# New slot lists for a two-layer cross-attention kernel: where maxima, first rows, loads and stores stand

### What does this kernel compute?

```python
x = x + attention0(layernorm(x), ctx, mask)   # 16 heads of 32; q, k, v from weights with biases
x = x + ffn0(layernorm(x))                    # rows quantised to 8 bits, ternary weight
x = x + attention1(layernorm(x), ctx)         # 16 heads of 64; q, k, v and an output product
x = x + ffn1(layernorm(x))                    # real(ifft(fft(x) @ w_freq)) + bias
```

### What was edited?

Only the lists and places change, and two sets. Fills, units, rows, biases, loads, weight maxima and splits are named in other slots, both in the repeated lists and in those of start and end. The unit X 6 joins those whose low halves GpSimd makes; the first pair of rows of layer norm 0 leaves GpSimd's set, so ScalarE makes their float32 copy. The clearing of the probability buffers moves ahead of the slots. The diff, cut to the repeated lists, part of the start's and end's lists, the sets, the last stores and VectorE's and GpSimd's first steps:

```diff
@@ -46,18 +46,18 @@
 
 NS = 18
 
-FILLS = [[("Z", "f", 0), ("Z", "f", 1)],
-         [("Z", "f", 2), ("Z", "f", 3)],
+FILLS = [[("Z", "f", 0), ("Z", "f", 1), ("Z", "f", 2)],
+         [("Z", "f", 3)],
          [("Y", "pv", 4), ("Y", "pv", 5), ("Y", "pv", 6), ("Y", "pv", 7)],
          [],
          [("Z", "out", 0)],
-         [("Z", "out", 1), ("X", "pv", 0)],
-         [("X", "pv", 1)],
-         [("Z", "out", 2), ("Z", "out", 3)],
-         [("Y", "q", 0), ("Y", "q", 1), ("Y", "q", 2), ("Y", "q", 3)],
+         [("Z", "out", 1)],
+         [("X", "pv", 0), ("X", "pv", 1)],
+         [],
+         [("Z", "out", 2), ("Z", "out", 3), ("Y", "q", 0), ("Y", "q", 1), ("Y", "q", 2), ("X", "pv", 2), ("Y", "q", 3)],
          [("Y", "q", 4)],
-         [("Y", "q", 5), ("X", "pv", 2)],
-         [("X", "pv", 3), ("Y", "q", 6), ("Y", "q", 7)],
+         [("Y", "q", 5), ("X", "pv", 3)],
+         [("Y", "q", 6), ("Y", "q", 7)],
          [("X", "f", 0)],
          [("X", "f", 1), ("W", "q", 0)],
          [("W", "q", 1), ("W", "q", 2)],
...
-             (-1, 0): [("S", "s", 2, 0), ("S", "s", 3, 0), ("S", "k0", 0, 0), ("S", "k0", 1, 0), ("S", "k0", 2, 0), ("S", "k0", 3, 0)],
-             (-1, 4): [("S", "k0", 4, 0), ("S", "k0", 5, 0), ("S", "k0", 6, 0)], (-1, 5): [("S", "k0", 7, 0)],
-             (-1, 8): [("S", "v0", 0, 0), ("S", "v0", 1, 0)], (-1, 9): [("S", "v0", 2, 0)],
-             (-1, 10): [("S", "v0", 3, 0), ("S", "v0", 4, 0), ("S", "t", 0, 0)], (-1, 11): [("S", "s", 4, 0)],
+OWN_FILLS = {(-1, 0): [("S", "s", 2, 0)],
+             (-1, 1): [("S", "k0", 0, 0), ("S", "k0", 1, 0), ("S", "k0", 2, 0), ("S", "k0", 3, 0)],
+             (-1, 2): [("S", "k0", 4, 0), ("S", "s", 3, 0)], (-1, 4): [("S", "k0", 5, 0)], (-1, 5): [("S", "k0", 6, 0)],
+             (-1, 6): [("S", "k0", 7, 0)], (-1, 8): [("S", "v0", 0, 0), ("S", "v0", 1, 0)],
+             (-1, 9): [("S", "v0", 2, 0), ("S", "t", 0, 0), ("S", "t", 1, 0)], (-1, 10): [("S", "v0", 3, 0)],
...
-             (8, 13): [("Y", "q", 7, 7)], (9, 1): [("Y", "pv", 0, 7), ("Y", "pv", 1, 7)],
-             (9, 2): [("Y", "pv", 2, 7), ("Y", "pv", 3, 7)],
-             (9, 3): [("Y", "pv", 4, 7), ("Y", "pv", 5, 7), ("Y", "pv", 6, 7), ("Y", "pv", 7, 7)],
-             (9, 4): [("Z", "out", 0, 7), ("Z", "out", 1, 7), ("Z", "out", 2, 7), ("Z", "out", 3, 7)],
-             (9, 5): [("Z", "f", 0, 6)], (9, 9): [("Z", "f", 1, 6)], (9, 11): [("Z", "f", 2, 6)],
-             (9, 13): [("Z", "f", 3, 6)], (9, 14): [("Z", "f", 0, 7)], (10, 1): [("Z", "f", 1, 7)],
-             (10, 4): [("Z", "f", 2, 7)], (10, 6): [("Z", "f", 3, 7)]}
+             (8, 8): [("Y", "q", 2, 7), ("Y", "q", 3, 7)], (8, 9): [("Y", "q", 4, 7)], (8, 12): [("Y", "q", 5, 7)],
+             (8, 13): [("Y", "q", 6, 7)], (8, 14): [("Y", "q", 7, 7)], (9, 0): [("Z", "f", 0, 6), ("Z", "f", 1, 6)],
+             (9, 2): [("Y", "pv", 0, 7), ("Y", "pv", 1, 7), ("Y", "pv", 2, 7), ("Y", "pv", 3, 7), ("Y", "pv", 4, 7), ("Y", "pv", 5, 7)],
+             (9, 3): [("Y", "pv", 6, 7), ("Y", "pv", 7, 7)], (9, 13): [("Z", "out", 0, 7)],
+             (9, 14): [("Z", "out", 1, 7), ("Z", "out", 2, 7)], (9, 17): [("Z", "out", 3, 7), ("Z", "f", 2, 6)],
+             (10, 3): [("Z", "f", 3, 6)], (10, 7): [("Z", "f", 0, 7), ("Z", "f", 1, 7)], (10, 12): [("Z", "f", 2, 7)],
+             (10, 16): [("Z", "f", 3, 7)]}
...
@@ -199,11 +201,11 @@
 LN0_STATS = 8
 HEADWISE = {("X", 0), ("X", 2), ("X", 4), ("X", 6), ("X", 7), ("Y", 1), ("Y", 3), ("Y", 4), ("Y", 6)}
 ROWS_BY_DVE = set()
-ROWS_BY_POOL = {(0, 0), (2, 0), (2, 2), (3, 0), (3, 2)}
-LOW_BY_POOL = {("X", 1), ("X", 4), ("X", 5), ("X", 7), ("Y", 0), ("Y", 1)}
-APPLY = {4: [(2, 2)], 7: [(1, 0)], 9: [(3, 0)], 10: [(0, 0)], 11: [(0, 2)], 13: [(1, 2)], 15: [(3, 2)], 17: [(2, 0)]}
-LOWER = {5: [(2, 2)], 7: [(1, 0)], 9: [(3, 0)], 10: [(0, 0)], 11: [(0, 2)], 13: [(1, 2)], 16: [(3, 2)], 17: [(2, 0)]}
-BIAS = {9: [(3, 0)], 11: [(1, 0)], 15: [(1, 2)], 16: [(2, 2)], 17: [(2, 0), (3, 2)]}
+ROWS_BY_POOL = {(2, 0), (2, 2), (3, 0), (3, 2)}
+LOW_BY_POOL = {("X", 1), ("X", 4), ("X", 5), ("X", 6), ("X", 7), ("Y", 0), ("Y", 1)}
+APPLY = {6: [(2, 2)], 7: [(1, 0)], 9: [(3, 0)], 10: [(0, 0)], 11: [(0, 2)], 13: [(1, 2)], 15: [(3, 2)], 17: [(2, 0)]}
+LOWER = {6: [(2, 2)], 7: [(1, 0)], 9: [(3, 0)], 10: [(0, 0)], 11: [(0, 2)], 13: [(1, 2)], 16: [(3, 2)], 17: [(2, 0)]}
+BIAS = {9: [(3, 0), (1, 0)], 15: [(1, 2)], 16: [(2, 2)], 17: [(3, 2), (2, 0)]}
 
...
-                if (i, s) == (10, 4):
+                if (i, s) == (10, 13):
                     store_last(0)
+                if (i, s) == (10, 14):
+                    store(5)
+                if (i, s) == (10, 16):
+                    store_last(1)
+                if (i, s) == (11, 0):
+                    store_last(2)
                 if (i, s) == (11, 1):
-                    store(5)
+                    store(6)
                 if (i, s) == (11, 2):
-                    store_last(1)
-                    store_last(2)
-                    store(6)
                     store_last(3)
...
             clear(mrow[:, :, :])
+            clear_probs()
 
             for g, (i, s) in enumerate(SLOTS):
                 if unit_at(g - 1):
                     normalise(*unit_at(g - 1))
                 for use in FOLDS[g]:
                     fold(use)
-                if (i, s) == (-1, 12):
+                if (i, s) == (-1, 2):
                     rstd_of(0, 0, NT, 0)
+                    bias_row("WV0", vb0, brow[:, 0:D], F_BV0, 0)
+                if (i, s) == (-1, 5):
                     first_rows(FIRST_ROWS[0])
-                    bias_row("WV0", vb0, brow[:, 0:D], F_BV0, 0)
-                if (i, s) == (-1, 13):
+                if (i, s) == (-1, 8):
                     first_rows(FIRST_ROWS[1])
-                if (i, s) == (-1, 17):
-                    clear_probs()
-                if (i, s) == (0, 15):
+                if (i, s) == (0, 16):
                     bias_row("WV1", vb1[0], brow[:, D:2 * D], F_BV1, 1)
+                if (i, s) == (0, 17):
                     bias_row("WV1", vb1[1], brow[:, 2 * D:3 * D], F_BV1, 2)
...
             first_maxima()
+            ln0(0)
             scaling("WK0")
             split_low("CTX")
-            split_low("WK0")
-            ln0(0)
             maximum("WQ0", wq0_in)
-            maximum("WV0", wv0_in)
-            with_bias("WV0", 1, vb0[0:1, :])
 
             for g, (i, s) in enumerate(SLOTS):
                 if (i, s) == (-1, 0):
+                    maximum("WV0", wv0_in)
+                    with_bias("WV0", 1, vb0[0:1, :])
+                    split_low("WK0")
+                if (i, s) == (-1, 2):
+                    maximum("WF", wf_in, 0, 8)
+                    split_low("WV0")
+                    rows_low(*FIRST_ROWS[0])
                     with_bias("WQ0", 1, k["bq0"][:, :])
                 if (i, s) == (-1, 3):
-                    maximum("WF", wf_in, 0, 8)
-                if (i, s) == (-1, 4):
-                    split_low("WV0")
-                    rows_low(*FIRST_ROWS[0])
+                    maximum("WF", wf_in, 1, 8)
+                if (i, s) == (-1, 7):
+                    ternary()
+                    joined_maximum("WF", 2)
+                    rows_low(*FIRST_ROWS[1])
+                if (i, s) == (-1, 10):
                     maximum("WK1", wk1_in, 0, 1)
-                if (i, s) == (-1, 7):
-                    maximum("WF", wf_in, 1, 8)
-                if (i, s) == (-1, 9):
-                    rows_low(*FIRST_ROWS[1])
-                    ternary()
                 if (i, s) == (-1, 11):
-                    joined_maximum("WF", 2)
                     split_low("WQ0")
-                if (i, s) == (-1, 12):
+                    mask_rows()
+                if (i, s) == (-1, 13):
                     factor(F_PV0, S_CTX, S_WV0, 1.0 / PS)
-                    mask_rows()
+                if (i, s) == (-1, 14):
                     small_factors()
...
```

More of the change, by code:

```diff
@@ L99 @@
 OWN = (-1, 0, 1, 7, 8, 9, 10, 11)
-OWN_FILLS = {
[8 rows of a table removed]
+OWN_FILLS = {(-1, 0): [("S", "s", 2, 0)],
[8 rows of a table added]
              (0, 5): [("S", "k1", 0, 0), ("S", "a", 6, 0)], (0, 6): [("S", "k1", 1, 0), ("X", "pv", 0, 0)],
@@ L112 @@
              (0, 10): [("S", "k1", 6, 0), ("X", "pv", 2, 0), ("S", "k1", 7, 0), ("S", "m", 0, 0), ("S", "m", 1, 0), ("X", "f", 0, 0)],
[1 row of a table removed]
[1 row of a table added]
              (0, 12): [("S", "k1", 8, 0), ("S", "k1", 9, 0)],
[12 rows of a table removed]
[13 rows of a table added]
              (7, 0): [("Z", "f", 0, 4), ("Z", "f", 1, 4), ("Z", "f", 2, 4)], (7, 1): [("Z", "f", 3, 4)],
              (7, 2): [("Y", "pv", 4, 5), ("Y", "pv", 5, 5), ("Y", "pv", 6, 5), ("Y", "pv", 7, 5)],
[17 rows of a table removed]
-OWN_UNITS = {(0, 0): ("X", 0, 0), (0, 1): ("X", 1, 0), (0, 3): ("X", 2, 0), (0, 4): ("X", 3, 0), (0, 5): ("X", 4, 0),
[1 row of a table removed]
[18 rows of a table added]
```

(131 more changed lines are left out.)

### Where does the old version spend its time?

How to read it: one execution, slowest core, us unless ns; L and a number is a source line. 1 busy time by engine, 2 the same in 40 slices (tenths; PEclk the granted TensorE clock), 3 DMA queues, 4 the chain that set the end, 5 groups by cost and what they waited for, 6 DMA issues and landing times. The chain is left out here.

```text
span 1052.3 us, 17974 instructions
## 1 busy us (share of the span) xinstructions
PE 904.6 (86%) x6236; PEld 498.7 (47%) x6236; DVE 837.3 (80%) x1451; ACT 639.2 (61%) x1792; POOL 576.9 (55%) x596
## 2 busy tenths in 40 slices
PE   0698988696888989998999899989999998798598
PEld 0446764252544554544455445545554545344343
DVE  7777968489999789979978997898889978755624
ACT  2435755275786487758765976697568756615610
POOL 2404774535274569456954784677378554636303
PEclk9999989798898999999999999999999999899599
DMA  9570475857574766765694669385946655621605
GB/s 290 133 173 20 102 147 131 166 119 206 95 124 96 132 113 125 151 137 108 119 190 92 119 114 201 66 152 105 204 78 128 120 91 117 109 64 36 125 1 160
DMA packets 352906, 130.41 MB, mean 124 GB/s; under 512 B 333487, under 2 KB 342640, under 8 KB 349999
## 3 DMA queue, kind: packets, MB, share of 16 engines
q1 hardware_dynamic: 352815, 129.25, 60.1%
HBM read 33.57 MB, written 15.96 MB: 47 GB/s over the span
## 5 line engine op out<-in xcount | busy, mean ns | idle before, releaser
L878 POOL TENSOR_TENSOR pr<-pr,sm 128x616 f32<-128x616 f32 x128 | 177.5, 1387 | 230.0 <-DVE sm L1391 230.0
L1031 ACT ACTIVATE pr<-scores,bound,factor 128x77 f32<-128x77 f32 x576 | 230.1, 418 | 6.9 <-ACT bound L1025 0.4
L262 PE MATMUL wb<-xT,wq_hl 128*128 128x512 f16 (+1 forms) x400 | 152.1, 380 | 14.7 <-DMA xT<-xh 7.7
L263 PE MATMUL wb<-xT,wq_hl 128*128 128x512 f16 (+1 forms) x400 | 151.8, 379 | 0.0
L264 PE MATMUL wb<-xT,wq_hl 128*128 128x512 f16 (+1 forms) x400 | 151.6, 379 | 0.0
L1031 ACT ACTIVATION_READ_ACCUMULATOR pr<-scores,bound,factor 128x1 f32 x576 | 119.3, 207 | 0.0
L1044 ACT ACTIVATE ph<-pr 128x618 f16<-128x618 f32 x128 | 93.3, 729 | 41.2 <-POOL pr L878 33.4
L262 PE MATMUL wb<-wo_hl,qc 128*128 128x512 f16 x276 | 106.0, 384 | 8.3 <-DVE wo_hl L1166 6.7
L263 PE MATMUL wb<-wo_hl,qc 128*128 128x512 f16 x276 | 105.7, 383 | 0.0
L264 PE MATMUL wb<-wo_hl,qc 128*128 128x512 f16 x276 | 105.6, 383 | 0.0
L1396 DVE SCALAR_TENSOR_TENSOR ph<-pr,ph 128x618 f16<-128x618 f32 x80 | 89.2, 1115 | 10.5 <-ACT ph L1044 10.2
(11 more groups left out here) (232 smaller groups left out, 2452.1 us busy)
## 6 DMA issues: line engine op xcount, KB each, us to landing
xr<-in_x SPq DMA_DIRECT2D x6, 1024.0 KB, 6.4
out_x<-xr SPq DMA_DIRECT2D x5, 1024.0 KB, 5.5
xr<-in_wk SPq DMA_DIRECT2D x3, 1024.0 KB, 7.1
xr<-in_wq SPq DMA_DIRECT2D x3, 1024.0 KB, 10.2
xr<-in_wv SPq DMA_DIRECT2D x3, 1024.0 KB, 5.7
k1b<-scr_k SPq DMA_DIRECT2D x16, 154.0 KB, 4.3
scr_k<-k1b SPq DMA_DIRECT2D x7, 308.0 KB, 7.3
x<-in_x SPq DMA_DIRECT2D x2, 1024.0 KB, 7.2
```

What stands on the lines that cost most here:

```text
L262: pe.matmul(out, lhs(0), rhs(0), start=start, stop=False, **kw)
L263: pe.matmul(out, lhs(0), rhs(1), start=False, stop=False, **kw)
L878: pool.tensor_tensor(v, v, s, ALU.mult).then_inc(probs_ready, 1)
L1031: ins = act.activation(pr[U % 3][:, h // 4, cols], sc[:, U % 2, h // 4, cols], ACT.Exp, bias=bound[:, U % 2, h:h + 1], scale=k["factor"][: ...
```

### What were the times without the change?

| what | before |
|---|---|
| median of 3 runs | 1057.13 us |
| profiled execution, its own time | 1054.12 us |
| its span | 1052.3 us |
| TensorE matmul busy | 904.6 us (86%) |
| VectorE busy | 837.3 us (80%) |
| ScalarE busy | 639.2 us (61%) |
| GpSimd busy | 576.9 us (55%) |
| mean granted TensorE clock | 0.952 |

### What did the forecast say?

TensorE was taken to bound the kernel in the middle, and VectorE to set the start. Middle 3, start 2 and end 4 us made 9 us off 1057.13, or 1048 us; range 1035 to 1060.

### Did it help?

Faster: a run takes 1.8% less time than it did.

The kernel after the change takes 1036.76 us (median of 4 runs, 1035.61 to 1040.61); before it took 1056.78 us (4 runs beside it, 1054.65 to 1057.41). The ratio is 0.9819 with a 95% interval of 0.9801 to 0.9836: 20 us or 1.8% faster. The forecast was 1048 us, 9 us faster.

What follows compares the result with a forecast made beforehand.

Steps and rivals of the forecast that it cites:

- The start: First slots, set by VectorE: key products about 1 us sooner, later drains offsetting earlier weight halves; 2 us won in all.
- The middle: Repeated batches: a shorter wait of the second attention's first scores for lowered queries; 3 us won over five batches.
- The end: Tail: Z f 0 and 1 of batch 6 fill the last values' 5.1 us wait for turned probabilities; 4 us won.
- a slower end: VectorE's maxima starve TensorE at the start, fuller slot 8 adds 1 us a batch: about 1063 us; slower 0.24.

Runs made afterwards that it cites:

- new middle alone: The kernel before with only the new repeated lists and the two sets, start and end as before: 1061.23 us, ratio 1.0044.
- new end alone: The kernel before with only the new order of slot rows 7 to 11: 1052.86 us, ratio 0.996.
- new first row as a whole: The kernel before with only the new order of slot row -1 and what stands ahead of the slots: 1046.71 us, ratio 0.9896.

### Why the forecast had the direction and not the size

**The main cause.** The kernel is 20.0 us faster because its start is 18.6 us shorter: with the new order of the first three rows of slots alone (with the loads and splits of the row behind them) it took 1038.15 us against 1056.78. The new middle alone cost 4.5 us, the new end alone gave 3.9. The three make 18.0 us, within their intervals of the whole. Two pieces of the start were run by themselves: a weight load that is asked for two slots later gave 6.2 us, and key banks that are drained later gave 3.1.

**The start was mis-sized, 2 us for 18.6.** This is the step that failed. A result of TensorE lies in one of four banks, and TensorE may fill a bank again only after ScalarE has taken the high half of the result and VectorE the low half: the bank is drained. The forecast said of the first row that the first key products start only a microsecond sooner, and that the drains of the key banks, put behind a maximum and two passes of lows, would cost about as much as the earlier weight halves win back. The first half was right: the first key bank was full 1.9 us sooner. The second was wrong in two ways.

It counted late drains as a loss without looking at what VectorE did between the early ones. In before VectorE stood idle 1.55 us and three times 1.03 us ahead of those four drains, because it kept to the pace at which TensorE filled the banks and ScalarE copied them. And it took the late drains for a new cost, where before already paid it: TensorE stood 3.4 us for a bank behind the eight key results, and the clock granted after that wait was 0.50 for 5.8 us. With the fills one slot later and VectorE's other work ahead of the drains, and nothing else, TensorE waited 2.0 us for a bank, the clock stayed at 1.00, the first values (v0 0) were full 4.2 us sooner, and the kernel took 1054.3 against 1057.42 us. In the kernel after, that wait is 1.0 us. How much of the 3.1 us is the wait and how much the clock is open. The new first row as a whole, which also closes 4.5 us of VectorE's waits in the later drains, gave 10.1 us. How those 10.1 us divide beyond the 3.1 is open too.

The Trainium skill, "Perfetto Trace Analysis", section "Matmuls", asks that independent matmul groups rotate through PSUM banks so that the drain of one overlaps the next group's matmuls. The trace agrees as far as TensorE goes (eight key results from 32.81 to 47.0 us in before without a wait), and adds the other side: the banks also let the draining engine come late (drains from 36.66 us before, from 39.25 us after).

**The two rows behind it were not looked at.** The forecast put the whole start down to its first row. Yet 8 us came between 160 and 212 us, and by the medians the two rows behind the first gave 8.5. There the DMA issuer had held a load of WQ1 for 7.3 us, until WV1's lows were made, with the stores of the last k1 keys behind it; ScalarE stood 15.1 us until a store had landed and its buffer was free; and TensorE then waited 5.6 us for that engine's exponentials. With that one load moved two slots later, and nothing else, the kernel took 1051.24 against 1057.42 us, and TensorE's 5.6 us were 0.4. The wait of 5.6 us could be read in before; what stood behind it was two engines away, in the issuer's own waits. In the whole change two softmax units also stand one slot earlier there, and what that adds was not run apart. The Trainium skill, "TensorE: Matmul & The Clock Gate", section "Architectural detail: the array is 16× 32×32, not 1× 128×128", says that ScalarE's queue is strictly first in, first out. The trace agrees: ScalarE began the exponentials of X 0 of batch 1, whose maxima VectorE had by 201.35 us, at 206.43 us, behind its drains of v1 0 (199.32 us), v1 1 (203.90) and v1 2 (205.55).

**The middle went the other way, 3 us won for 4.5 us lost.** The forecast counted 3 us won of the 9.5 us that the second attention's first scores wait for lowered queries in five batches, and took the other waits for unchanged. That wait did fall, to 4.3 us in the kernel after. But with the new middle alone the others grew by more: for turned rows from 4.3 to 6.8 us in four batches, for turned probabilities from 1.9 to 5.9. TensorE's waits in four batches rose from 22.9 to 27.0 us, and the kernel took 1061.23 us. The unit X 6, whose lows GpSimd now makes, took 11.5 us of such passes off VectorE over the whole kernel, but VectorE's lows of rows took 7.3 us more (1471 ns each on the mean before, 1624 with the new middle alone). TensorE's waits that ended on VectorE shrank by 1.4 us in four batches, all others grew by 5.5. The change's own middle takes back a quarter of its start.

**The end was right in size, 4 us for 3.9, by luck, and wrong in the reason.** The forecast let two tiles of the last product (Z f of batch 6) fill the 5.1 us in which the last values wait for turned probabilities. They do not: that wait still stands, at 5.6 us in the kernel after. They stand ahead of the first of these values, and take 5.2 us. With the new end alone they were paid for by another wait, of 2.71 us, that is gone, and by 36 value matmuls that took 4.08 us at a higher granted clock and not 6.94; so the last values were full only 0.2 us later than before. These 36 took 5.76 to 7.21 us in the six profiled executions with the old end and 4.08 in the two with the new one. Behind the output product two tiles fewer then stand ahead of the last batch's, and the last tile came 3.9 us sooner.

**Against a slower end.** The forecast's way to a slower kernel was TensorE starved at the first banks and a microsecond of bank waits a batch in the middle. TensorE was not starved: 1.0 us of bank wait in after, 3.4 in before. The middle did lose 1.1 us a batch, but to waits for turned rows, turned probabilities and ScalarE.

### What carries over to other kernels?

Where one engine makes and another drains, look at the idle time of the drainer between drains. If the drainer is the busier one, try its other work ahead of the drains and let the banks fill up; then check the wait that the making engine has (2.0 us here, 3.4 with early drains) and the clock that it is granted. Read a long wait back through every list it crosses: here the DMA issuer, holding a load 7.3 us, also held the three stores behind it, and one line moved was worth 6.2 us. Size a gain in TensorE's waits and in its clock: of the 14.8 us between the two profiled executions, half was the same matmuls at a higher clock. And time the parts of a reordering apart: here one part lost 4.5 us inside a gain of 20.

### What did the runs show of the hardware?

TensorE's clock. In before TensorE stood 3.4 us behind its key products, and the clock granted from 50.4 to 56.2 us was 0.50; with the first banks alone moved it stood 2.0 us there, and the clock stayed at 1.00. A matmul of 128x512 took 0.63 us at the one and 0.38 at the other.

GpSimd and VectorE. Some instructions of the two lengthened beside each other. GpSimd's pass over one row of 512 numbers took 1.48 us in before, with VectorE mostly idle beside it, and 2.52 us in after, beside VectorE's lows. The row of GpSimd's timeline in before:

```profile
37.34 1.48 POOL L841 TENSOR_SCALAR qc<-wq_hl 1x512 f16<-1x512 f32 x1
```

In after:

```profile
35.51 2.52 POOL L848 TENSOR_SCALAR qc<-wq_hl 1x512 f16<-1x512 f32 x1
```

VectorE's first rows' lows took 1.22 us in before, 1.62 us in after (from 36.61 us on, beside this pass) and 2.17 us with the first banks alone moved, where GpSimd's last pass of the bias row (1.15 us in before) took 2.20 us beside it. The Trainium skill, "SBUF — State Buffer", section "SBUF: two separate sides", says that a VectorE instruction with two SBUF inputs and a GpSimd instruction that reads SBUF hold a shared port pair in turn, each for its whole length. The runs agree only in part. Three of the lengthenings (GpSimd's 1.48 to 2.52 and 1.15 to 2.20 us, VectorE's 1.22 to 2.17) are about as long as waiting for the other to end. But in after VectorE's lows ran from 36.61 to 38.23 us, only 0.40 us longer than before, while GpSimd's pass (35.51 to 38.03 us) was still going on; and with the first banks alone moved that pass took 1.48 us beside WV0's lows, which took 2.75 us and not 2.35. GpSimd's times are rough, and no run here took the two apart. Over the whole kernel the rows' lows went from 1471 to 1601 ns on the mean; with the new middle alone it was 1624, with the new start alone 1492, so this comes with the middle.
